# Cleared-tile products ahead of the loads, keys in two jobs, and a new order of the prologue's jobs

**Trace summary.** The page is one execution under the profiler, slowest core; times in us unless marked ns, Lnnn a source line. Parts: engine busy times, 40 slices in busy tenths (PEclk is TensorE's granted clock), DMA queues, the critical chain, the costliest instruction groups (busy, mean ns, idle before and its releaser), DMA issues.

```text
span 202.3 us, 4378 instructions
## 1 busy us (share of the span) xinstructions
PE 177.6 (88%) x1523; PEld 122.0 (60%) x1523; DVE 117.9 (58%) x384; ACT 79.9 (39%) x169; POOL 67.6 (33%) x104
## 2 busy tenths in 40 slices
PE   0596999999999999999999998429999999999960
PEld 0464875676877777777676866215646867754420
DVE  0338755357744765285265736803798377778963
ACT  2225257656574755756556575110102332200000
POOL 3408551401804407205023050687430000017760
PEclk9999999999999999999999999955999999999998
DMA  5999990000000000000000000122250646624574
GB/s 148 233 364 374 383 336 0 3 2 3 2 3 0 3 0 3 2 3 0 5 0 3 0 3 0 52 78 105 81 156 26 205 138 190 198 79 142 181 248 158
DMA packets 18099, 19.78 MB, mean 98 GB/s; under 512 B 2998, under 2 KB 15518, under 8 KB 18078
## 3 DMA queue, kind: packets, MB, share of 16 engines
q1 hardware_dynamic: 16080, 15.68, 23.9%
q0 software_dynamic: 1152, 3.15, 5.0%
q10 hardware_dynamic: 846, 0.67, 1.4%
HBM read 10.84 MB, written 8.65 MB: 96 GB/s over the span
## 4 chain that ended last, share of the span: by engine, by line
PE 62%; POOL 11%; DVE 9%; issue 9%; DMA 5%; DVEq 3%; POOLq 1%; ACT 1%; ACTq 0%
PE bank L886 8%; PE s_ps L866 8%; PE bank L956 7%; PE bank L916 6%; PE bank L971 6%; PE bank L847 5%; POOL xn L400 5%; PE bank L943 4%; PE bank L989 3%; PE s_ps L1009 3%; PE bank L925 3%; DVE ys L687 2%; PE bank L949 2%; DMA x_sb<-in_x_dram 2%; PE bank L963 2%
## 5 line engine op out<-in xcount | busy, mean ns | idle before, releaser
L562 DVE TENSOR_REDUCE smax<-bank 128x4 f32<-128x308 f32 x64 | 26.1, 470 | 36.2 <-PE bank L847 36.1
L479 ACT ACTIVATE probs<-s_ps 77x512 f32<-77x512 f32 x64 | 32.7, 590 | 20.6 <-PE s_ps L870 20.6
L971 PE MATMUL bank<-we_sb,xn2T 128*128 128x512 f32 x64 | 30.1, 625 | 0.0
L338 POOL TENSOR_TENSOR rstd<-mv,minus_half 128x2 f32<-128x2 f32 x8 | 5.7, 706 | 60.6 <-DVE mv L542 60.5
L866 PE MATMUL s_ps<-qT,kz 32*77 32x256 f32 x256 | 23.4, 389 | 0.0
L400 POOL DMA_INDIRECT xn<-sorted_y,row x12 | 11.7, 976 | 34.5 <-DMA sorted_y<-ys 31.1
L1009 PE MATMUL s_ps<-we_sb,xsT 128*128 x76 | 20.6, 394 | 0.8 <-ACT xsT L487 0.5
L971 PEld LDWEIGHTS bank<-we_sb,xn2T 128*128 128x128 f32 x64 | 12.7, 202 | 14.1 <-issue 13.9
L765 DVE SCALAR_TENSOR_TENSOR x_sb<-bank,ohg,x_sb 128x256 f32<-128x256 f32 x32 | 15.4, 480 | 4.2 <-PE bank L971 3.8
L886 PE MATMUL bank<-probs,vaug 77*32 77x256 f32 x256 | 17.5, 386 | 0.0
L751 DVE SCALAR_TENSOR_TENSOR x_sb<-be_sb,ohg,x_sb 128x256 f32<-128x256 f32 x32 | 15.5, 484 | 3.1 <-issue 3.1
(11 more groups left out here) (110 smaller groups left out, 272.4 us busy)
## 6 DMA issues: line engine op xcount, KB each, us to landing
xs<-sorted_x SPq DMA_DIRECT2D x19, 128.0 KB, 2.2
sorted_y<-ys SPq DMA_DIRECT2D x19, 128.0 KB, 1.8
x_sb<-in_x_dram SPq DMA_DIRECT2D x8, 256.0 KB, 7.2
we_sb<-in_L_ffn_expert_w_dram SPq DMA_DIRECT2D x8, 256.0 KB, 6.3
out_dram<-x_sb SPq DMA_DIRECT2D x6, 256.0 KB, 2.6
sorted_x<-zeros SPq DMA_DIRECT2D x5, 256.0 KB, 6.1
sorted_x<-zeros SPq DMA_DIRECT2D x3, 384.0 KB, 6.2
be_sb<-in_L_ffn_expert_b_dram SPq DMA_DIRECT2D x8, 128.0 KB, 5.9
```

What stands on the lines that cost most here:

```text
L479: a.activation(probs[:, n % U].rearrange("p r s -> p (r s)"), s_ps[r][0:SK, :], ACT.Exp).then_inc(S["exp"], 1)
L562: v.tensor_reduce(smax[:, i, 4 * r:4 * r + 4], bank_of["mx", b, k][:, 0:4 * SK].rearrange("p (h k) -> p h k", k=SK), AX_X, ALU.max).then_i ...
L971: last = m_(dst[:], xn2T[:, c, t // T % 2, t % T * P:(t % T + 1) * P], we_sb[:, c, 2 * e2:2 * e2 + 2, :].rearrange("p e n -> p (e n)"), st ...
```

**Starting point.**

| what | value |
|---|---|
| median of 3 runs | 204.74 us (203.91 to 204.84) |
| the profiled execution, its own time | 204.02 us |
| its span in the trace | 202.3 us |
| TensorE busy | 177.6 us, 88% of the span |
| VectorE, ScalarE, GpSimd busy | 117.9, 79.9, 67.6 us |
| share of TensorE in the chain that ended last | 62% |
| first product of the program starts | 5.79 us |
| first scores of step 0 start | 27.20 us |

**Reference program.**

```python
def _L0_xattn_ref(x, y, Wq, bq, Wk, bk, Wv, bv, Wo, bo):
    q = _split_heads(x @ Wq + bq)
    k = _split_heads(y @ Wk + bk)
    v = _split_heads(y @ Wv + bv)
    scores = jnp.einsum('bhqd,bhkd->bhqk', q, k) * scale
    weights = jax.nn.softmax(scores, axis=-1)
    out = jnp.einsum('bhqk,bhkd->bhqd', weights, v)
    ...
    return out @ Wo + bo
...
x = x + _L0_xattn_ref(_layernorm(x, axis=-1), ctx_768, ...)
x = x + _L0_ffn_ref(_layernorm(x, axis=-1), ...)   # expert = argmax of the router; gate * (x @ We + be)
```

**Change tried.** A bfloat16 tile `idle` is cleared by VectorE, and TensorE multiplies it 13 times into the PSUM tile `s_ps[3]` before anything else. Keys of one half become two jobs, one for each 128 channels; ScalarE reads the first and VectorE the second, as before. The jobs of the two prologue steps stand in a new order on TensorE and so on ScalarE. ScalarE scales the query bias after the first context copy. VectorE takes the moments of sequence 1 ahead of the first keys, the second keys ahead of the second part of the maxima, and the moments of sequence 2 after the negated maxima. GpSimd sets the ones of `vaug` ahead of the first norm.

```diff
--- before.py
+++ after.py
@@ -59,6 +59,7 @@
         s_ps = [ctx.enter_context(nc.psum_tensor(f"s_ps{i}", [P, 512], F32)) for i in range(RG)]
         bank = [ctx.enter_context(nc.psum_tensor(f"bank{i}", [P, 512], F32)) for i in range(NBANK)]
 
+        idle = sb("idle", [P, 512], BF16)
         ident = sb("ident", [P, P])
         identb = sb("identb", [P, P], BF16)
         iota_e = sb("iota_e", [P, NE])
@@ -143,7 +144,7 @@
         ys = [sb(f"ys{n}", [P, DM]) for n in range(YRING)]
         xsT = [sb(f"xsT{n}", [P, DM]) for n in range(2)]
 
-        names = ("zeroed ident masks parity slots pick vaug_set wq wk wv bk bq bv wo bo router we be bqs bkp bvb "
+        names = ("idle zeroed ident masks parity slots pick vaug_set wq wk wv bk bq bv wo bo router we be bqs bkp bvb "
                  "ctxT ctxT_sb kT kz_act kz_dve xT xT_sb q q_sb "
                  "v v_sb bn1 ag1 var1 rstd1 xn1 bvo bo2 xbias mx smax nmh nml nm nm_sb "
                  "scores exp pv pv_sb oT rec onorm aT aT_sb wo_ps x2 bn2 ag2 var2 rstd2 xn2 x2T x2T_sb "
@@ -175,10 +176,11 @@
 
             m, f, k = step + MAXI, step + FRONT, step + BACK
             if step == -FRONT:
-                plan = [("ctx", 0, 0), ("xT", 0, 0), ("keys", 0, 0), ("q", 0, 0), ("mx", 0, 0), ("ctx", 1, 0)]
+                plan = [("ctx", 0, 0), ("keys", 0, 0), ("xT", 0, 0), ("keys", 0, 1), ("q", 0, 0), ("ctx", 1, 0),
+                        ("v", 0, 0), ("mx", 0, 0), ("keys", 1, 0), ("keys", 1, 1)]
             elif step == -MAXI:
-                plan = [("xT", 1, 0), ("v", 0, 0), ("mx", 0, 1), ("keys", 1, 0), ("q", 1, 0), ("xT", 2, 0),
-                        ("nm", 0, 0), ("v", 1, 0), ("bvo", 0, 0)]
+                plan = [("mx", 0, 1), ("xT", 1, 0), ("v", 1, 0), ("q", 1, 0), ("nm", 0, 0), ("xT", 2, 0),
+                        ("bvo", 0, 0)]
             elif step == SORT:
                 plan = [("pv", k, 1), ("S", step, 0), ("S", step, 1), ("oT", k, 0), ("oT", k, 1), ("x2T", k - 1, 0),
                         ("pv", step, 0), ("lg", k - 1, 0), ("aT", k, 0), ("S", step, 2), ("S", step, 3),
@@ -342,13 +344,13 @@
                                     ALU.add, ALU.mult).then_inc(S["xn2"], 1)
 
             g.memset(slot_of[:], 0.0).then_inc(S["slots"], 1)
+            g.memset(vaug[:, :, :, DH:2 * DH], 1.0).then_inc(S["vaug_set"], 1)
             norm1(0)
 
             pool.wait_ge(S["slots"], 1)
             g.affine_select(out=slot_of[:], in_=slot_of[:], compare_op=ALU.not_equal, fill=1.0, base=0,
                             pattern=[[-HEADS, P // HEADS], [-1, HEADS]], channel_multiplier=1).then_inc(S["slots"], 1)
             norm1(1)
-            g.memset(vaug[:, :, :, DH:2 * DH], 1.0).then_inc(S["vaug_set"], 1)
             norm1(2)
 
             g.iota(iota_e[:], pattern=[[1, NE]], base=0, channel_multiplier=0,
@@ -490,9 +492,6 @@
                 act.wait_ge(s_rt[group(t0)], 2)
                 a.activation(elg[:, t0:t1], lgm[:, t0:t1], ACT.Exp).then_inc(s_elg[group(t0)], 1)
 
-            act.wait_ge(S["bq"], 16)
-            a.mul(bq_s[:], bq_sb[:], SCALE).then_inc(S["bqs"], 1)
-            act.wait_ge(S["bqs"], 1)
             take = {"x2T": take_x2T, "xT": take_xT, "v": take_v, "q": take_q, "aT": take_aT, "nm": take_nm,
                     "ctx": take_ctxT, "keys": take_keys}
             for step in STEPS:
@@ -501,8 +500,12 @@
                         take_scores(b, c // PAR)
                     elif kind == "pv":
                         take_pv(b, c)
-                    elif kind in take:
+                    elif kind in take and (kind, c) != ("keys", 1):
                         take[kind](b)
+                    if (kind, b) == ("ctx", 0):
+                        act.wait_ge(S["bq"], 16)
+                        a.mul(bq_s[:], bq_sb[:], SCALE).then_inc(S["bqs"], 1)
+                        act.wait_ge(S["bqs"], 1)
                 if step == -FRONT:
                     act.wait_ge(S["bv"], 16)
                     a.copy(bv_bc[:], bv_sb[:].unsqueeze(2).broadcast_to([P, C, P])).then_inc(S["bvb"], 1)
@@ -687,6 +690,7 @@
                 v.tensor_tensor(ys[n % YRING][:].unsqueeze(1), s_ps[2 + n % 2][:, 0:DM].unsqueeze(1),
                                 be_sb[:, bass.ds(e, 1), :], ALU.add).then_inc(S["y_sb"], 1)
 
+            v.memset(idle[:], 0.0).then_inc(S["idle"], 1)
             first_moments(0)
             dve.wait_ge(S["masks"], 3)
             v.tensor_reduce(parity[:], half_of[:].rearrange("p a b -> p b a"), AX_X, ALU.add).then_inc(S["parity"], 1)
@@ -699,19 +703,19 @@
             for step in STEPS:
                 m, f, k = step + MAXI, step + FRONT, step + BACK
                 if step == -FRONT:
+                    first_moments(1)
                     take_keys(0)
-                    first_moments(1)
                     dve.wait_ge(S["slots"], 2)
                     v.tensor_reduce(slot_1[:], slot_of[:].rearrange("p a h -> p h a"), AX_X, ALU.add).then_inc(S["pick"], 1)
                     dve.wait_ge(S["pick"], 1)
                     v.tensor_copy(pick[:], slot_1[:].unsqueeze(2).broadcast_to([P, HEADS, SK])).then_inc(S["pick"], 1)
                     maxima(0, 0)
-                    first_moments(2)
+                    take_keys(1)
                     continue
                 if step == -MAXI:
                     maxima(0, 1)
-                    take_keys(1)
                     neg_max(0)
+                    first_moments(2)
                     first_moments(3)
 
                     dve.wait_ge(S["bvo"], 1)
@@ -817,15 +821,14 @@
                                          ctx_sb[:, half * HB + b, c * DCC:(c + 1) * DCC], ident[0:SK, 0:SK])
                     last.then_inc(S["ctxT"], 1)
 
-            def keys(half):
+            def keys(half, m):
 
                 pe.wait_ge(S["wk"], 16)
                 pe.wait_ge(S["ctxT_sb"], CC * (half + 1))
-                for m in range(C):
-                    for c in range(CC):
-                        last = m_(s_ps[C * half + m][:, 0:HB * SK], wk_sb[:, c, m * P:(m + 1) * P],
-                                  ctxT[:, c, half_keys(half)], start=(c == 0), stop=(c == CC - 1))
-                    last.then_inc(S["kT"], 1)
+                for c in range(CC):
+                    last = m_(s_ps[C * half + m][:, 0:HB * SK], wk_sb[:, c, m * P:(m + 1) * P],
+                              ctxT[:, c, half_keys(half)], start=(c == 0), stop=(c == CC - 1))
+                last.then_inc(S["kT"], 1)
 
             def freed(j):
 
@@ -894,7 +897,7 @@
                 if kind == "ctx":
                     return context(b)
                 if kind == "keys":
-                    return keys(b)
+                    return keys(b, k)
                 if kind == "mx":
                     return maxima(b, k)
                 if kind == "pv":
@@ -1010,6 +1013,10 @@
                               we_sb[:, c, bass.ds(e, 1), :], start=(c == 0), stop=(c == C - 1))
                 last.then_inc(S["y"], 1)
 
+
+            pe.wait_ge(S["idle"], 1)
+            for _ in range(13):
+                m_(s_ps[RG - 1][:], idle[:, 0:P], idle[:], start=True, stop=True)
             pe.wait_ge(S["ident"], 2)
             for step in STEPS:
                 for j in jobs_at(step):
```

**Forecast.** Waits on loads and between engines bound the first 27.2 us, TensorE what follows. Of 2.1 us less TensorE time, 1.4 us was to reach the first scores and then the end almost whole: 203.3 us, range 202.2 to 204.6.

**Outcome.** Faster: a run takes 0.65% less time than it did.

The changed kernel takes 203.2 us in the median of 20 runs (202.22 to 204.94), the kernel before 204.73 us in 20 runs (203.06 to 205.73). The ratio is 0.9935 with a 95% interval from 0.9911 to 0.9959: 1.3 us faster, with 0.8 to 1.8 us as the interval. The profiled execution took 203.72 us and has a span of 202.0 us. Medians take in every run, while ratios leave out runs over 1.5% above the fastest of their kernel: none of these 40, but further down one of 28 of the kernel before (207.19 us), one of 12 of the new order alone (206.35 us) and four of the 11 with the products alone (205.74 to 208.14 us).

What follows compares the result with a forecast made beforehand.

Steps and rivals of the forecast that it cites:

- the sum: Start of TensorE's work: 0.5 us from context transposes plus 1.6 us from first key products, 2.1 us less TensorE time.
- 0.7 us given back: Cleared-tile products before the context transposes: at the slow rate throughout they end at about 6.5 us and give back 0.7.
- This term: Prologue, first maxima: start only about 1.3 us earlier, with context and values now ahead of them.
- The chain named for this stretch: Behind the second maxima: negated maxima, moments and norm of sequence 2, about 3.8 us, so its transpose starts near 24.2.
- Its last terms: Before the first scores: sequence 2's transpose from near 24.2 us; transpose and bias product, 1.5 us, put scores at 25.8.
- half a microsecond more: At the first scores: gain beyond the 1.4 us sum if the norm of sequence 2 does not hold TensorE.

**Why the prediction was right.**

**The main cause.** The kernel became 1.3 us faster because TensorE's first real work runs at the higher of its two rates (1.2 and 2.4 GHz). Thirteen products on a cleared tile, from 1.25 to 6.14 us, while the engine would have waited for the context, lift the rate: the context transposes take 0.70 instead of 1.23 us and the first keys 2.47 instead of 3.95 us. With the products alone, in the old order, the first scores start at 25.11 us instead of 27.20 and the kernel takes 0.9903 of its former time (0.9861 to 0.9945). With the new order alone it takes 0.9969 and 1.0018 of it in two sets of runs on two chips, both intervals with 1 inside, and with four products, which end 2.23 us before the context lands, 1.005 (1.0017 to 1.0082). The traces show the cause more firmly than the times do: the medians with and without the products alone, 203.35 and 204.8 us, are only 0.7% apart, and the 11 runs with them reach from 202.15 to 208.14 us.

With the products alone the gain can be followed step by step. The first keys end 2.10 us earlier (11.22 against 13.32 us): 1.71 us because they take 2.24 instead of 3.95 us, and 0.39 us because the transposes of the first tokens ahead of them take 0.66 instead of 1.12 us. What the context transposes save is no part of it, since TensorE waits behind them for the first norm, 0.80 us with the products and 1.44 us without.

The rule behind it is in the Trainium skill, "TensorE: Matmul & The Clock Gate", section "Part 1: The HAM clock gate": "the default state is throttled, and activity releases the throttle", with 1.2 and 2.4 GHz as the two states. The traces agree: 0.42 to 0.43 us from one 512-column product to the next at first, and about half of it at the end. The same section says that the moment of the change moves from run to run; here all 13 products ran at the low rate in one kernel's trace (5.73 us in all) and three weight loads fell into 0.58 us at the end in another (4.89 us in all).

**Point by point.**

- That the first products run at a lower rate and lose 2.1 us, 0.5 in the context transposes and 1.6 in the first keys: measured 0.53 + 1.48 = 2.0 us. Right as far as it goes; the transposes of the first tokens, which the sum left out, save another half of a microsecond (0.60 instead of 1.12 us).
- That the products on the cleared tile end near 6 us: they ended at 6.14 us in the profiled execution. With the products alone they ended at 6.98 us and the context transposes began at 6.77, 0.98 us later than before; the prediction had allowed for an end at 6.5 us and 0.7 us given back. Nothing was given back there, since TensorE only waited less for the first norm; in the new order, where the first keys follow the context directly, no trace has such a late end.
- That the first maxima start 1.3 us earlier: they started at 13.94 instead of 15.98 us, 2.0 us earlier. This term was mis-sized. The prediction had the first queries some 2 us earlier and 0.7 us of it lost to the second context transposes and the first values, now ahead of the maxima. The queries start 2.52 us earlier (10.64 against 13.16 us), and only 0.48 us is lost, since TensorE had waited 0.93 us there for ScalarE's copy of the queries and the added work fills that wait.
- That the second maxima start near 18.8 us, the transpose of sequence 2 near 24.2 and the first scores at 25.8: measured 18.58, 24.09 and 25.52 us. The chain named for this stretch, from the negated maxima over moments and norm of sequence 2 to its transpose, is the one of the trace, where TensorE waits 1.49 us for that norm. That the second maxima are only 0.2 us off where the first are 0.7 us off is in part luck: between them VectorE waits 0.88 us for TensorE's second keys, a wait that the prediction does not name. Its last terms, 24.2 and 1.5 us, also add up to 25.7 and not 25.8 us.
- That half a microsecond more is to be had if that norm does not hold TensorE: mis-sized. With its moments put back behind the first maxima, the first scores start at 24.10 us, 1.42 us before the changed kernel, because VectorE had 0.88 us of idle time there and the second maxima moved by only 0.26 us. This is one trace of each, and the times of the two kernels (0.9894 with 0.9847 to 0.9942, and 0.9949 with 0.9914 to 0.9984) do not tell them apart.
- That the gain of the first scores reaches the end almost whole: it is whole, 1.68 us, at the last step of the sort (125.18 against 126.86 us). In the tail the two profiled executions differ by more than the change: the first gather starts 0.07 us earlier after than before. The medians of 20 runs differ by 1.5 us and the ratio stands for 1.3 us (0.8 to 1.8), so most of it arrives; how much the tail keeps is open.

What the prediction left unsaid is that the two halves of the change do not share in the gain. It had the time right with both halves in one sum. The order as it stands is not what helps: it moves the first scores to 28.03 and 26.47 us in two traces on two chips against 27.20, and together with the products to 25.52 and 25.92 us against 25.11 with the products alone. What costs in it is the place of the moments of sequence 2: without that move the first scores start at 24.10 us, 1.01 us ahead of the products alone.

**What to carry to other kernels.**

Compare the duration of the same instruction at the start of a kernel and later: where the first take much longer (here 3.95 against 2.34 us) and TensorE waits for loads before them, products on a cleared tile can run in that wait. Thirteen that reached up to the first real work lifted the rate, four that ended 2.23 us ahead of it brought nothing; which of the two, the number or the gap, decides was not tried. When a producer is moved behind a long chain on its engine, look at who reads it: moments put where VectorE was idle cost 0.26 us, and behind the maxima they held TensorE for 1.49 us. Small gains early in a program are best checked at a milestone before the tail: the two traces of the new order alone are 1.56 us apart at the first scores and still at the last step of the sort (127.70 and 126.14 us), but 2.49 us at the first gather (182.94 and 180.45 us).

**What the runs showed that was not expected.**

The granted clock column read 1.00 over the first microseconds in every trace, also from 1.25 to 4.90 us where the products started 0.43 us apart, at half rate; only durations show the start. And one and the same kernel, the new order without the products, had its first scores at 28.03 and at 26.47 us in two executions on two chips: 0.5 us of it is the landing of the context, and the rest the rate, with 2.26 against 1.55 us for the same four instructions of the keys and 2.27 against 1.89 us for the eight of the queries behind them. The moment at which the rate rises moves within one chip too: the 13 products, from 1.25 us on each time, took 5.73 us in the old order, 4.76 us in the changed kernel and 4.64 us in the one with the moments of sequence 2 moved back.
